# Layer-1 attention: adding the bias of V in VectorE's eviction instead of in PSUM by TensorE

## The chip, the cores and the metric

The kernel runs on one core of one Trainium2 chip. The metric is the device time of one execution in microseconds (us), as the median of several runs. The engines are called PE (TensorE), DVE (VectorE), ACT (ScalarE), POOL (GpSimd) and SP (SyncE, which here only issues DMAs).

## What is computed

The program is two pre-norm transformer layers, float32 throughout, on 8 sequences of 512 tokens with 128 features: attention and a mixture of experts, twice. The change is in the second attention:

```python
cp = leaky_relu(einsum('btd,cd->btc', representations, Wc) + bc)
q = cp[..., :128].reshape(B, T, 16, 8)
k = cp[..., 128:256].reshape(B, T, 16, 8)
v = cp[..., 256:].reshape(B, T, 16, 64)
attn = softmax(einsum('bqhd,bkhd->bhqk', q, k) / SCALE)
out = einsum('bhqk,bkhd->bqhd', attn, v).reshape(B, T, 1024)
proj = leaky_relu(einsum('btv,dv->btd', out, Wo) + bo)
```

The values V of one sequence are 512 tokens by 1024 columns, and `bc[256:]` is the bias of those 1024 columns. It lies along the free axis of the tile, so it differs from column to column and is the same on each partition.

## The kernel before

`attention1` writes the program of every engine out by hand. Each engine walks the same three loops: `time` from -2 to 8, `p` from 0 to 7 (pair of heads) and `v` from 0 to 3 (block of 128 tokens). One pass of `time` is called a turn here, and a step is written (p, v); a turn has 32 steps. Turn n does the scores, exponents and weighted sums of sequence n, and prepares the next ones: turns -2 and -1 only prepare.

In each step PE issues, in this order, the scores of the pair (`scores`, two 512-column bf16 matmuls, L1005), the same product again for the row maxima (`maxima`, two matmuls, L1016, into one of two `work` buffers), at most one auxiliary job (`aux`), and the weighted sum of V of two steps earlier (`values`, L1030). The list `AUX` fixes which auxiliary job sits in which step and for which sequence. All auxiliary jobs share a single PSUM bank, `AX1`: PE may start one only when the one before it has been read out (`aux_free`). The jobs that matter here are, in the order of one turn: SUM3 at (0,2), VB0 (0,3), MT1 (1,0), VB1 (1,1), VB2 (1,3), VB3 (2,1), SUM0 (2,2), ..., PJB (3,1) and (3,2), PTR (4,1), ..., XT (5,0), VA0 (5,1), Q (5,2), VA1 (5,3), K (6,0), VA2 (6,1), SUM2 (6,2), MT0 (6,3), VA3 (7,1), PJA (7,2) and (7,3), where PJ is the output projection that starts with `project`. VA and VB are the two halves (512 columns each) of V, four token blocks each, so there are 8 V jobs for each of 8 sequences: 64. The VA jobs run one turn ahead.

A V job of before is two products into `AX1`: `ones3` (3 x 128) times `BV` (the bias split into three bf16 parts, 3 x 512), L1071, and then `XT` times `WC` in float32, L1072, which the profile counts as two instructions. ACT copies the sum to `V` (L961); in the step after, DVE applies the leaky slope in SBUF (`leaky_values`, L841).

On DVE a step begins with `reduce` (L834, the row maxima of one `work` buffer, 128 x 1024). Behind it come, where a step has them: the leaky slope of the step before, `reciprocals` (L856, which waits for the sums of the softmax to come back from a DMA round trip; at v = 1 of odd p), `leaky_qk` (L845, at (6,1)), `rest_parts` (L850, at (6,3)), and last the eviction of this step's auxiliary job if it is DVE's (XT, SUM, PJB, PTR). POOL adds probabilities (L775), multiplies the context by the reciprocals (`normalise`, L783) and splits the maxima. SP's queue, in order, carries the restacking of Q and K for the next sequence (12 DMAs) and the softmax sums (`store_sums`, `fold_sums`, `store_recips`, `spread_recips`).

The split of the bias into parts happens once, at the head of the stage: SP loads it to one row, DVE splits it in four small instructions (L807 to L813) ahead of its first layer norm, and SP copies the parts to `BV`.

## Time and profile before

| | before |
|---|---|
| runs | 1784.54, 1778.50, 1775.39 us; median 1778.5 |
| the profiled execution's own time | 1784.97 us |
| its span in the profile | 1782.9 us, mean granted clock of PE 0.871 |
| layer-1 attention | from about 684 to about 1443 us of the span |
| busy over the span | PE 1336.1 us, DVE 927.1, ACT 787.3, POOL 808.1 |
| between 720 and 1430 us | PE issues 8 x 8 V jobs, DVE 256 reductions |

Times of the trace are counted from the start of its span. An instruction's row has its start, its duration, and in brackets the idle time of its engine before it and what ended that. A PE matmul's duration is longer than the distance to the next one, since they are pipelined: what a matmul costs PE is read from start to start.

### The profile page before, as it was taken

What the parts mean: (1) busy time and instruction counts of PE and PEld (TensorE: products, weight loads), DVE (VectorE), ACT (ScalarE), POOL (GpSimd) and SP (SyncE); (2) the same over time, 40 slices, a digit from 0 to 9 for tenths busy, and PEclk for the clock granted to TensorE, in tenths of its full rate; (3) what the DMA queues carried; (4) which work ended last, traced back from release to release, by engine and by line L of the source; (5) the groups of instructions that cost most, each with busy time, mean ns of one, the idle gap of its engine ahead of it and who ended that gap; (6) DMA issues with size and microseconds to landing.
All of it is one profiled execution on the core that took longest, in us unless ns stands there. A gap on an engine that the chain in (4) does not pass through costs nothing. (4 is left out here: it accounts for less than half of the span.)

```text
span 1782.9 us, 24615 instructions
## 1 busy us (share of the span) xinstructions
PE 1336.1 (75%) x8250; PEld 602.9 (34%) x8250; DVE 927.1 (52%) x1537; ACT 787.3 (44%) x1491; POOL 808.1 (45%) x854
## 2 busy tenths in 40 slices
PE   3588888988706951499999999999999950059891
PEld 1233433433505840122222222222222240058881
DVE  4466666665321225476867676767766233012223
ACT  1266666667202421166565656565656510024330
POOL 3133333333054430057676656576666704744441
PEclk9999989999557985599999999999999955579996
DMA  2332222230033742122221212121210103137665
GB/s 69 78 89 81 85 86 76 64 84 21 1 113 110 203 123 61 29 67 57 48 61 44 69 39 67 47 61 44 64 41 26 38 13 107 51 89 202 192 194 153
DMA packets 143405, 140.32 MB, mean 79 GB/s; under 512 B 23074, under 2 KB 117730, under 8 KB 140227
## 3 DMA queue, kind: packets, MB, share of 16 engines
q1 hardware_dynamic: 123522, 118.01, 24.9%
q0 software_dynamic: 7104, 14.66, 2.4%
q10 hardware_dynamic: 12672, 6.29, 1.3%
q8 instruction: 60, 0.98, 0.2%
q14 instruction: 47, 0.38, 0.1%
HBM read 97.65 MB, written 40.47 MB: 77 GB/s over the span
## 5 line engine op out<-in xcount | busy, mean ns | idle before, releaser
L834 DVE TENSOR_REDUCE A_neg_max<-A_work 128x2 f32<-128x1024 f32 x256 | 309.9, 1218 | 173.5 <-PE A_work L1016 173.0
L775 POOL TENSOR_TENSOR A_prob_sums<-A_probs 128x1024 f32<-128x1024 f32 x128 | 303.0, 2367 | 174.8 <-ACT A_probs L930 174.4
L930 ACT ACTIVATE A_probs<-A_scores 128x512 f32<-128x512 f32 x512 | 277.7, 596 | 177.7 <-PE A_scores L1005 173.9
L1030 PE MATMUL A_o<-A_probs,A_v 128*64 128x512 f32 x1024 | 279.3, 625 | 1.9 <-ACT A_ctxT L937 1.9
L1537 ACT ACTIVATE F_hT<-F_hp,F_w 128x256 f32<-128x256 f32 x252 | 105.5, 471 | 298.7 <-PE F_hp L1505 297.5
L332 ACT ACTIVATE A_probs<-A_scores 128x512 f32<-128x512 f32 (+1 forms) x384 | 179.6, 521 | 93.1 <-PE A_scores L403 93.0
L1597 POOL DMA_INDIRECT results<-F_ys,F_xs x126 | 121.6, 965 | 161.6 <-DVE F_ys L1560 141.0
L1494 PE MATMUL F_tp<-identf,F_xs 128*128 128x128 f32 x126 | 27.2, 302 | 170.9 <-DMA F_xs<-x_slots 170.6
L1016 PE MATMUL A_work<-k_stack,q_stack 48*128 48x512 bf16 x512 | 105.0, 395 | 44.4 <-DMA k_stack<-qk_scratch 32.1
L257 DVE TENSOR_REDUCE A_neg_max<-A_work 128x8 f32<-128x1024 f32 x64 | 78.4, 1225 | 113.8 <-PE A_work L421 112.6
L1505 PE MATMUL F_hp<-F_xsT,F_w 128*128 128x256 f32 x504 | 124.2, 391 | 0.0
L1515 PEld LDWEIGHTS F_yp<-F_w,F_hT 128*128 128x128 f32 x1008 | 122.1, 192 | 3.2
L1515 PE MATMUL F_yp<-F_w,F_hT 128*128 128x128 f32 x1008 | 122.4, 275 | 0.0
L403 PE MATMUL A_scores<-q_stack,k_stack 64*128 64x512 bf16 (+3 forms) x512 | 98.0, 324 | 24.2 <-DMA q_stack<-A_max_rows 11.7
L783 POOL TENSOR_TENSOR A_ctxT<-A_ctxT,A_recip 128x512 f32<-128x512 f32 x64 | 93.3, 1459 | 46.5 <-DMA A_recip<-A_recips 46.5
L1554 DVE TENSOR_TENSOR F_y_biased<-F_yp,F_b 128x256 f32<-128x256 f32 x63 | 26.8, 425 | 167.9 <-PE F_yp L1515 167.9
L1005 PE MATMUL A_scores<-q_stack,k_stack 64*128 64x512 bf16 x512 | 107.4, 392 | 0.0
L1587 POOL DMA_INDIRECT x_slots<-F_xn,F_slot x96 | 92.8, 967 | 29.6 <-issue 28.3
L1548 DVE COPY F_xsT<-F_tp 128x256 f32<-128x256 f32 x63 | 26.5, 421 | 150.9 <-PE F_tp L1494 149.9
L221 POOL TENSOR_SCALAR_AFFINE_SELECT A_probs<-A_probs 128x256 f32<-128x256 f32 x64 | 26.1, 408 | 171.4 <-ACT A_probs L332 171.4
L1005 PEld LDWEIGHTS A_scores<-q_stack,k_stack 64*128 64x128 bf16 x512 | 29.0, 93 | 211.1 <-issue 120.0
L1030 PEld LDWEIGHTS A_o<-A_probs,A_v 128*64 128x64 f32 x1024 | 51.2, 136 | 144.3 <-issue 104.8
(209 smaller groups left out, 2042.9 us busy)
## 6 DMA issues: line engine op xcount, KB each, us to landing
A_recip<-A_recips SPq DMA_DIRECT2D x64, 256.0 KB, 3.9
F_w<-in_L_ffn_w SPq DMA_DIRECT2D x63, 258.0 KB
F_w<-in_L_ffn_w SPq DMA_DIRECT2D x63, 256.0 KB
qk_scratch<-A_qk_parts SPq DMA_DIRECT2D x64, 192.0 KB, 3.2
x_slots<-zero SPq DMA_DIRECT2D x16, 520.0 KB, 3.6
F_xs<-x_slots SPq DMA_DIRECT2D x63, 130.0 KB
q_stack<-qk_scratch SPq DMA_DIRECT2D x32, 192.0 KB
k_stack<-qk_scratch SPq DMA_DIRECT2D x32, 192.0 KB
```

Of the source, the lines that this page charges most:

```text
L332: act.activation(PT[:, s % 4, half, at:at + width], S[:, half, 0:width], ACT.Exp, scale=scale).then_inc(exp_done, 1)
L403: i = pe.matmul(S[:, half, at:at + T - kt * P], KA[r:r + KZ, b % 2, p, kt * P:(kt + 1) * P], QA[r:r + KZ, b % 2, p, kt * P:T], start=True, ...
L775: pool.tensor_tensor(PS[:, s % 3, c], PT[:, n % RING], PT[:, n % RING + 1], ALU.add)\
L834: dve.tensor_reduce(M[:, g % 2, v, 2 * i:2 * i + 2], WORK[:, m % 2], AX.X, ALU.max, negate=True).then_inc(w_free, 1)
L930: act.activation(PT[:, n % RING, half, :], S[:, half, :], ACT.Exp, scale=scale).then_inc(exp_done, 1)
L1005: pe.matmul(S[:, half, :], KA[r:r + KZ, b % 2, p, v * P:(v + 1) * P], QA[r:r + KZ, b % 2, p, :], start=True, stop=True).then_inc(s_full, 1)
L1016: i = pe.matmul(WORK[:, m % 2, half, :], QA[r:r + KQ, b % 2, p, v * P:(v + 1) * P], KA[r:r + KQ, b % 2, p, :], start=True, stop=True)
L1030: i = pe.matmul(O[DV * half:DV * half + DV, :], V[:, kt, at:at + DV], PT[:, n % RING, half, :], start=(kt == 0), stop=(kt == TT - 1))
L1505: i = pe.matmul(HP[:, 2 * u + half, a * TS:(a + 1) * TS], W1[:, m, c * P:(c + 1) * P], XST[:, u, :], start=True, stop=True)
L1515: i = pe.matmul(YP[:, u, s * P:(s + 1) * P], HT[:, u, c, s * P:(s + 1) * P], W2[:, m, c, :], start=(c == 0), stop=(c == HC - 1))
L1537: act.activation(HT[:, u, c, :], HP[:, 2 * u + c // 2, (c % 2) * TS:(c % 2 + 1) * TS], func, bias=W1[:, m, H + c:H + c + 1]).then_inc(h_do ...
L1597: pool.indirect_dma_start(ybuf, bass.IndirectOffsetOnAxis(ap=XS[:, m, c, D:D + 1].bitcast(U32), axis=0), YS[:, u, c, :], None).then_inc(y_ ...
```

## The change

The bias is loaded once with each of its 1024 columns repeated on all 128 partitions (512 KB in float32, a fifth DMA behind the weights on SP's queue, and a fifth one that `weights` waits for). PE issues only the float32 product. DVE reads `AX1`, adds `BV` and writes `V`, in the place of the step where DVE's evictions stand; ACT does nothing for V. The split of the bias, its three small DMAs and two semaphores go.

```diff
-        BV = sb("b_v", [PARTS, 2, T], BF16)
-        ones3 = sb("ones3", [PARTS, P], BF16)
+        BV = sb("b_v", [P, 2, T])
...
-        LANDED = 16 * 4
+        LANDED = 16 * 5
...
-                sp.dma_start(BROW, w["bc"][256:].rearrange("(o h n) -> o h n", o=1, h=2)).then_inc(bias_in, 16)
...
-                sp.wait_ge(bias_step, 4)
-                for i in range(PARTS):
-                    sp.dma_start(BV[i:i + 1, :, :], BPARTS[:, i, :, :]).then_inc(ready, 16)
+                sp.dma_start(BV[:, :, :], w["bc"][256:].rearrange("(a h n) -> a h n", a=1, h=2)
+                             .broadcast_to([P, 2, T])).then_inc(weights, 16)
...
-                dve.wait_ge(bias_in, 16)
-                dve.tensor_copy(BPARTS[:, 0], BROW).then_inc(bias_step, 1)
-                dve.wait_ge(bias_step, 1)
-                dve.tensor_tensor(BROW, BROW, BPARTS[:, 0], ALU.subtract).then_inc(bias_step, 1)
-                dve.wait_ge(bias_step, 2)
-                dve.tensor_copy(BPARTS[:, 1], BROW).then_inc(bias_step, 1)
-                dve.wait_ge(bias_step, 3)
-                dve.tensor_tensor(BPARTS[:, 2], BROW, BPARTS[:, 1], ALU.subtract).then_inc(bias_step, 1)
...
+                def biased_values(name, b):
+                    t, half = int(name[2]), int(name[1] == "B")
+                    dve.wait_ge(aux_full, aux_turn[(name, b)] + 1)
+                    if b == 0:
+                        dve.wait_ge(weights, LANDED)
+                    if b >= 1:
+                        dve.wait_ge(pv_done, TT * (PAIRS * b if half else PAIRS * (b - 1) + 4))
+                    dve.tensor_tensor(V[:, t, half * T:(half + 1) * T], AX1[:, :], BV[:, half, :],
+                                      ALU.add).then_inc(aux_free, 1)
...
-                    if name == "XT":
+                    if name[0] == "V":
+                        biased_values(name, b)
+                    elif name == "XT":
...
-                        act.activation(V[:, t, half * T:(half + 1) * T], AX1[:, :], ACT.Copy).then_inc(aux_free, 1)
...
-                        pe.matmul(AX1[:, :], ones3[:, :], BV[:, half, :], start=True, stop=False)
                         i = pe.matmul(AX1[:, :], XT[:, b % 2, t * P:(t + 1) * P], WC[:, at:at + T],
-                                      start=False, stop=True)
+                                      start=True, stop=True)
```

On DVE, steps (6,1) to (7,1) of turn 0 read as follows before: the reduction and `leaky_qk` of (6,1), the reduction, the leaky slope of VA2 and the eviction of SUM2 of (6,2), the reduction and `rest_parts` of (6,3), and the reductions of (7,0) and (7,1) with the reciprocals. (Instructions of one kind in a row are one line with their count.)

```order
L834 TENSOR_REDUCE A_neg_max<-A_work 128x2
L845 SCALAR_TENSOR_TENSOR A_qk<-A_qk 128x1024
L834 TENSOR_REDUCE A_neg_max<-A_work 128x2
L841 SCALAR_TENSOR_TENSOR A_v<-A_v 128x512
L868 COPY A_sums<-A_aux 128x512
L834 TENSOR_REDUCE A_neg_max<-A_work 128x2
L850 TENSOR_TENSOR A_qk<-A_qk,A_qk_parts 128x1024
L834 TENSOR_REDUCE A_neg_max<-A_work 128x2 x2
L856 RECIPROCAL A_recip_fold<-A_sums_fold 128x16
```

The same steps of the changed kernel, whose lines are numbered anew (L817 is the reduction, L838 `leaky_qk`, L834 the leaky slope, L863 the eviction of SUM2, L843 `rest_parts`, L849 the reciprocals, and L827 the new addition):

```order
L817 TENSOR_REDUCE A_neg_max<-A_work 128x2
L838 SCALAR_TENSOR_TENSOR A_qk<-A_qk 128x1024
L827 TENSOR_TENSOR A_v<-A_aux,A_b_v 128x512
L817 TENSOR_REDUCE A_neg_max<-A_work 128x2
L834 SCALAR_TENSOR_TENSOR A_v<-A_v 128x512
L863 COPY A_sums<-A_aux 128x512
L817 TENSOR_REDUCE A_neg_max<-A_work 128x2
L843 TENSOR_TENSOR A_qk<-A_qk,A_qk_parts 128x1024
L817 TENSOR_REDUCE A_neg_max<-A_work 128x2 x2
L849 RECIPROCAL A_recip_fold<-A_sums_fold 128x16
L827 TENSOR_TENSOR A_v<-A_aux,A_b_v 128x512
```

The evictions of VA2 and VA3 now stand on DVE, VA2's behind `leaky_qk` and VA3's behind the reciprocals; before, both were on ACT's queue, behind the exponents of their step.

## Rows read from the trace of the kernel before

**Rows 1.** The page: busy tenths of PE in 40 slices.
```profile
PE   3588888988706951499999999999999950059891
```

**Rows 2.** Groups, 720 to 1430 us: count | busy us, mean ns | idle.
```profile
L1071 PE MATMUL A_aux<-A_b_v,A_ones 3*128 3x512 bf16 x64 | 25.0, 391 | 2.1 <-DVE A_xT L862 0.8 <-ACT A_qk L954 0.7
L841 DVE SCALAR_TENSOR_TENSOR A_v<-A_v 128x512 f32<-128x512 f32 x64 | 51.4, 803 | 0.0
L961 ACT ACTIVATE A_v<-A_aux 128x512 f32<-128x512 f32 x64 | 38.2, 597 | 67.5 <-PE A_aux L1072 67.5
```

**Rows 3.** Timeline of PE at VB0 of turn 6: start, duration, instruction.
```profile
1276.53 0.39 PE L1071 MATMUL A_aux<-A_b_v,A_ones 3*128 3x512 bf16 x1
1276.84 1.12 PE L1072 MATMUL A_aux<-A_w_c,A_xT 128*128 128x512 f32 x2
...
1279.44 0.61 PE L1054 MATMUL A_aux<-identb,A_max_parts 128*6 128x128 bf16 x8
```

**Rows 4.** Timeline of DVE beside it.
```profile
1276.63 1.23 DVE L834 TENSOR_REDUCE A_neg_max<-A_work 128x2 f32<-128x1024 f32 x1 [0.83 <-PE A_work L1016]
```

**Rows 5.** Line L871 (the addition in PJB): min/median/max ns.
```profile
L871 DVE TENSOR_TENSOR A_proj<-A_aux,A_proj_a x8: 673/683/692, 874.1 to 1440.8; 128x512 f32<-128x512 f32 x8
```

**Rows 6.** Timeline of DVE, steps (6,1) to (7,1) of turn 2.
```profile
989.38 3.39 DVE L845 SCALAR_TENSOR_TENSOR A_qk<-A_qk 128x1024 f32<-128x1024 f32 x1
...
993.83 0.68 DVE L841 SCALAR_TENSOR_TENSOR A_v<-A_v 128x512 f32<-128x512 f32 x1
994.42 0.68 DVE L868 COPY A_sums<-A_aux 128x512 f32<-128x512 f32 x1
...
996.16 2.87 DVE L850 TENSOR_TENSOR A_qk<-A_qk,A_qk_parts 128x1024 f32<-128x1024 f32 x1
998.95 2.34 DVE L834 TENSOR_REDUCE A_neg_max<-A_work 128x2 f32<-128x1024 f32 x2
1001.21 0.24 DVE L856 RECIPROCAL A_recip_fold<-A_sums_fold 128x16 f32<-128x16 f32 x1
```

**Rows 7.** Timeline of PE in the same steps: SUM2, MT0, PJA.
```profile
991.05 1.92 PE L1079 MATMUL A_aux<-A_prob_sums,A_ones 128*32 128x512 f32 x16
...
995.16 0.61 PE L1054 MATMUL A_aux<-identb,A_max_parts 128*6 128x128 bf16 x8 [0.63 <-DVE A_sums L868]
...
1001.81 1.98 PE L1037 MATMUL A_aux<-A_ctxT,A_w_oT 128*128 128x512 f32 x4
```

**Rows 8.** Line L845 (`leaky_qk`): min/median/max ns.
```profile
L845 DVE SCALAR_TENSOR_TENSOR A_qk<-A_qk x8: 1214/3383/3390, 698.5 to 1250.6; 128x1024 f32<-128x1024 f32 x8
```

**Rows 9.** Timeline of PE after a wait at (4,0) of turn 3.
```profile
1051.80 0.61 PE L1016 MATMUL A_work<-k_stack,q_stack 48*128 48x512 bf16 x2 [2.18 <-DVE A_neg_max L834]
...
1053.39 1.98 PE L1030 MATMUL A_o<-A_probs,A_v 128*64 128x512 f32 x4
...
1056.26 2.83 PE L1079 MATMUL A_aux<-A_prob_sums,A_ones 128*32 128x512 f32 x16
```

**Rows 10.** Windows: PE, PEld, DVE, ACT, POOL busy, granted clock, DMA share, GB/s.
```profile
1052.00:1056.00 4.00, 4.00 (x14) 1.14 (x12) 3.21 (x4) 0.59 (x1) 3.77 (x6) 0.50 0.00 0
```

**Rows 11.** Timeline of DVE at VB1, (1,1) of turn 4.
```profile
1111.99 0.25 DVE L856 RECIPROCAL A_recip_fold<-A_sums_fold 128x16 f32<-128x16 f32 x1 [2.34 <-DMA A_sums_fold<-A_sums]
```

**Rows 12.** Timeline of PE: the bias product of VB2, two steps later.
```profile
1112.96 0.38 PE L1071 MATMUL A_aux<-A_b_v,A_ones 3*128 3x512 bf16 x1
```

**Rows 13.** Timeline of POOL behind it, up to PJB.
```profile
1127.25 1.27 POOL L783 TENSOR_TENSOR A_ctxT<-A_ctxT,A_recip 128x512 f32<-128x512 f32 x1 [6.27 <-DMA A_recip<-A_recips]
```

**Rows 14.** Timeline of PE at PJB, (3,2) of turn 4.
```profile
1131.04 2.19 PE L1037 MATMUL A_aux<-A_ctxT,A_w_oT 128*128 128x512 f32 x4
```

**Rows 15.** Timeline of DVE at the head of the stage.
```profile
685.90 0.68 DVE L807 CAST A_ctxT<-A_ctxT 1x1024 bf16<-1x1024 f32 x1 [1.87 <-DMA A_ctxT<-in_L_attn_bc]
```

**Rows 16.** Timeline of PE at the head of the stage: the first Q.
```profile
692.77 2.08 PE L1065 MATMUL A_aux<-A_xT,A_w_c 128*128 128x512 f32 x2 [0.78 <-DVE A_xT L862]
```

**Rows 17.** DMA of the last weight, `w_oT` (512 KB), issued at 686.3.
```profile
DMA to landing us min/median/max: 5.4/5.4/5.4
```

More of the change, by code:

```diff
@@ L591, in attention1 @@
         AX1 = ps("aux", [P, T])
-        BROW = CT[0:1, 0:2, :]
-        BPARTS = CT[0:1, 2:5, :].bitcast(BF16).rearrange("o i (h n) -> o i h n", h=2)
         sums = [nc.dram_tensor(f"A1_sums{n}", [4, T], F32).ap() for n in range(GROUPS)]
         recips = [nc.dram_tensor(f"A1_recips{n}", [4, T], F32).ap() for n in range(GROUPS)]
-        bias_in = sem("bias_in")
-        bias_step = sem("bias_step")
         weights = sem("weights")
@@ L748, in _ @@
             def _(pool):
-                pool.memset(ones3[:, :], 1.0).then_inc(ready, 1)
                 pool.memset(ones[:, :], 1.0).then_inc(ready, 1)
@@ L955, in evacuate @@
                                        bias=BQK[:, a:a + 1]).then_inc(aux_free, 1)
-                    elif name[0] == "V":
-                        t, half = int(name[2]), int(name[1] == "B")
-                        act.wait_ge(aux_full, k + 1)
-                        if b >= 1:
-                            act.wait_ge(pv_done, TT * (PAIRS * b if half else PAIRS * (b - 1) + 4))
-                        act.activation(V[:, t, half * T:(half + 1) * T], AX1[:, :], ACT.Copy).then_inc(aux_free, 1)
                     elif name == "PJA":
@@ L1068, in aux @@
                         if name == "VA0" and b == 0:
-                            pe.wait_ge(ready, 16 * PARTS + 2)
+                            pe.wait_ge(ready, 1)
                         at = 256 + half * T
-                        pe.matmul(AX1[:, :], ones3[:, :], BV[:, half, :], start=True, stop=False)
                         i = pe.matmul(AX1[:, :], XT[:, b % 2, t * P:(t + 1) * P], WC[:, at:at + T],
-                                      start=False, stop=True)
+                                      start=True, stop=True)
                     elif name[0:3] == "SUM":
```

## The prediction

> **What bounds the kernel now.** The page comes first. From slice 17 on, PE is busy nine tenths or more in every slice of layer-1 attention [rows 1], so what is taken off PE there comes off the time, and what makes PE wait is added to it. The chain of waits at the end of the program lies in the last layer and says nothing here. So the question is not how much work the change removes, but whether the single auxiliary bank comes free in time once DVE, not ACT, empties it. I read the groups by line for the counts, then the timelines of PE and DVE side by side at each V step of a turn. The pattern repeats from turn to turn within a tenth of a microsecond.
>
> **What PE saves.** The bias product runs 64 times with a mean row of 391 ns [rows 2], but matmuls overlap: from its start at 1276.53 to that of the float32 product at 1276.84 PE loses 0.31 us, 0.32 in most turns [rows 3]. Turn -1, where PE waits for DVE anyway, holds four of the 64. The other 60 are worth 60 x 0.32 = 19.2 us if nothing else comes.
>
> **What the eviction costs.** ACT's copy takes 0.60 us [rows 2]. The trace of before has the operation that replaces it: the addition in PJB also reads the bank and one SBUF tile and writes SBUF, 128 x 512 in float32, and takes 0.68 us at the median, 0.673 to 0.692 over eight cases [rows 5]. I take 0.68 us. As an upper bound for one beside POOL I have 0.80 us, the mean of the leaky slope of the same size, which works on SBUF alone [rows 2]; it would add 0.12 us at each place below where DVE is late.
>
> The Trainium skill, SBUF — State Buffer, section "Who interferes with whom", says that a DVE instruction with at most one SBUF input and outside the two-port modes doesn't contend with GpSimd, while one with two SBUF inputs can block for the whole of GpSimd's instruction. By that rule the new addition stays at 0.68 and the sum is as below; the eight cases agree. With the other reading it would be about a microsecond more over all.
>
> **Where DVE is in time.** An ordinary V step, VB0 of turn 6: DVE's reduction runs from 1276.63 to 1277.86 [rows 4]. The float32 product ends at 1277.96 and without the bias 0.32 earlier, at 1277.64 [rows 3]. So the addition would run from 1277.9 to 1278.6, and the next job wants the bank at 1279.44 - 0.32 = 1279.12 [rows 3]. Half a microsecond is left. The whole 0.32 us is kept. VA0 and VA1 look the same in turns 0 to 6, VB0 to VB3 in turn 0, and VA2 and VA3 in turn 6, which prepares no further Q and K: 14 + 4 + 2 = 20 jobs, -6.4 us.
>
> **VB in turns 1 to 7.** Two things take back part of it. VB1 now stands behind the reciprocals, which wait for a DMA round trip: in turn 4 they end at 1112.24 [rows 11]. The round trip starts behind MT1, so VB0's saving moves it to 1111.92, and the bank comes free 0.7 us later, at 1112.62. VB2 started at 1112.96 [rows 12] and now wants to start at 1112.96 - 0.64 = 1112.32: PE waits 0.3 us. I take that for most turns, and about 1 us for turns 2 and 6, where the round trip is longer. Further on, POOL's `normalise` waits 6.27 us for the same round trip [rows 13], and the fourth product of PJB already waits for POOL: 2.19 us for four, where four take 1.98 [rows 14, 7]. The round trip moves by VB0's 0.32 us alone. PE can arrive earlier but not leave earlier. So in six turns I keep 0.32 us instead of 1.28, and in turn 7, with no restacking on SP's queue, all of it: -1.9 - 1.3 = -3.2 us. Turn 6 gets +1.2 us for its late round trip. Together -2.0 us. The bounds are -8 us (all kept) and +2 us.
>
> **VA2 and VA3 in turns 0 to 5: the place that decides.** DVE is busy without a gap from 988.2 us to 1001.45 in turn 2 [rows 6], just in step with PE. VA2's addition comes behind `leaky_qk`, which ends at 992.77 [rows 6]. So the bank is free at 993.5, while SUM2 started at 991.05 before [rows 7] and would now want to start at 990.7. PE stands still for 2.7 us. Step by step from there: SUM2 from 993.5, full at 995.4 (1.92 us), while DVE does the reduction and the leaky slope to 995.4 and evicts SUM2 until 996.1. PE does the values (1.0), scores and maxima (0.5) and reaches MT0 at 996.9 instead of 995.16 [rows 7]. DVE waits for those maxima until 997.05, reduces until 998.3, does `rest_parts` in 2.87 us until 1001.1, two reductions until 1003.3, the reciprocals until 1003.5 and VA3's addition until 1004.2. PJA then starts at 1004.2 instead of 1001.81 [rows 7]: +2.4 us in each of six turns, with both bias products' 0.64 us already in it. The lower bound is DVE's chain with just the two additions in it and no other wait: 1001.45 + 1.36 = 1002.8, +1.0 us. Behind PJA's start DVE catches up, as it had 0.5 us idle there.
>
> The stretch has a second price. At (4,0) of turn 3 PE idles 2.18 us for a reduction, and then runs at half clock: the granted clock is 0.50 over 1052 to 1056 [rows 10], so 1.2 of 2.4 GHz, and the four products of `values` take 1.98 us [rows 9] and SUM0 2.83, where 1.92 is what the same job takes at full clock [rows 9, 7]. The other two idle stretches of 2.2 us, in turns 2 and 4, are followed by half clock too, and none of the shorter ones is. The new idle time of 2.7 us is longer than these. I price it at +0.9 us a turn, the loss of one set of rows there (2.83 - 1.92), since DVE and not PE sets the pace in much of what follows. The dear end is 2.9 us, my estimate for all that ran slowly in turn 3 (7.2 us from 1051.80 to the next `values`, against 4.3 at full clock). The cheap end is nothing.
>
> Per turn +3.3 us, six turns +19.8 us; bounds 6 x 1.0 = +6 and 6 x 5.3 = +32 us.
>
> **Head and first turn.** DVE's layer norm stood behind the split of the bias: idle 1.87 us until 685.90, then four instructions to 689.8 [rows 15]. It can now start 5 us earlier. But the first Q at 692.77 [rows 16] also waits for the weights, of which the last landed at 686.3 + 5.4 = 691.7 [rows 17]. Behind it now come 512 KB more. In those 5.4 us the 640 KB ahead of `w_oT` landed too, so I estimate 5.4 x 512 / 1152 = 2.4 us for 512 KB, less 0.4 us for the load that is gone: 693.7, or +1.0 us. At the dear end the spread takes 5.4 us for itself, +3.9 us; at the cheap end it is hidden, -1.4 us, as the normalised input is ready early. In turn -1 DVE gains 0.9 us from shorter products and pays two additions: +0.5 us.
>
> **Sum.** -6.4 - 2.0 + 19.8 + 1.0 + 0.5 = +12.9 us. It is made against the profiled execution, 1784.97 us, which gives 1797.9; that execution lies 6.5 us above the median of the runs shown, so against 1778.5 the forecast is 1791 us, +0.7%. ACT loses 38 us of work; I cost that at nothing, since ACT waited for PE's products (67.5 us before these very copies [rows 2]) and PE not for ACT.
>
> **The rivals.**
>
> Rival 1, the same mechanism without the half clock. The stall at SUM2 is there, but dense products on both sides of it keep the clock up. Then the sum is -6.4 - 2.0 + 6 x 2.4 + 1.5 = +7.5 us, 1786 us, which can hardly be told from no change (a measurement of this kernel can tell about 0.5%, 9 us). With the low bound of the stretch it is about -1 us, 1778. For it: DVE could absorb part. Against it: three of three like stretches lost the clock.
>
> Rival 2, faster: `leaky_qk` gets short. It takes 3.38 us at the median but 1.21 in turn -2 [rows 8], where POOL does nothing beside it; in turn 2 POOL's addition starts 0.06 us ahead of it. If the shifted rhythm lets DVE go first, VA2's bank is free at 991.3, 0.6 us after SUM2 wants it, and `rest_parts` may shorten likewise. Then no stretch costs more than it saves: the six turns give about -0.3 each, -8.4 - 1.8 + 1.5 = -9 us, 1770 us; with PJB's wait shifted too it nears 1760. It decides from a `leaky_qk` below about 1.6 us. Against it: that start depends on the maxima and the exponents of (6,1), both in front of the removed product, so their distance should stay.
>
> The same page and section of the Trainium skill says that the order of issue decides which of the two engines blocks. That is Rival 2's mechanism, and by it 2.2 us of each stretch hang on 0.06 us.
>
> Rival 3, much slower: half clock at the dear price in every turn, and VB1's wait growing. -6.4 + 2 + 6 x 5.3 + 1.5 = +29 us, 1807 us.
>
> **Chances.** Forecast (1787.5 to 1800) 0.45; Rival 1, 0.30; Rival 2, 0.10; Rival 3, 0.15. The range runs from 1775, which takes in Rival 1 with its low bound, to 1804, near the dear end; it leaves out most of Rival 2 and half of Rival 3. Slower by over 0.5% is the forecast, Rival 3 and a small part of Rival 1: 0.62. Within 0.5%: most of Rival 1 and a little of Rival 2: 0.29. Faster: 0.09.
>
> **What would show it.** In the changed kernel's PE timeline a distance of 0 between maxima's 0.31 us and the float32 product in ordinary steps; an idle stretch of about 2.7 us ahead of SUM2 in turns 0 to 5, ended by DVE's addition, and half clock behind it; PJA about 2.4 us later or more against step (6,1); the addition's rows at 0.68 us; the first Q at 693 to 694.5. The prediction is wrong if `leaky_qk` reads 1.2 us, if SUM2 waits less than 1 us, or if the VB steps keep their whole gain.

## The result: slower by 1.5%, twice what was forecast

The changed kernel takes 1804.2 us at the median (1801.98 to 1817.69), the kernel before 1780.4 beside it: ratio 1.0151, 95% interval 1.0093 to 1.0209, so +23.8 us where +12.5 was forecast. It lies just above the top of the range. The profiled execution takes 1802.33 us, its span is 1800.6.

The profile page after: engines' busy time, and the slices of PE. Where [rows 1] has nines alone from slice 17 on (the first is slice 0), slices 19 and 25 now have an 8.

```profile
PE 1321.6 (73%) x8186; PEld 596.8 (33%) x8186; DVE 968.4 (54%) x1597; ACT 748.7 (42%) x1427; POOL 803.5 (45%) x853
...
PE   3588888888607941599899999899999951058991
```

The groups after, 720 to 1450 us, answer to [rows 2]: PE's wait for the new addition ahead of the SUM jobs, the leaky slope on V, and the addition.

```profile
L1067 PE MATMUL A_aux<-A_prob_sums,A_ones 128*32 128x512 f32 x512 | 67.4, 648 | 31.1 <-DVE A_v L827 25.8 <-DVE x L874 5.3
L834 DVE SCALAR_TENSOR_TENSOR A_v<-A_v 128x512 f32<-128x512 f32 x64 | 66.4, 1037 | 0.0
L827 DVE TENSOR_TENSOR A_v<-A_aux,A_b_v 128x512 f32<-128x512 f32 x64 | 42.6, 665 | 2.2 <-PE A_aux L1060 2.1
```

The slope is the surprise. Its instruction was not touched, and it grew from 51.4 us in [rows 2] to 66.4. By single lines (min/median/max ns) the addition is what [rows 5] promised, and `leaky_qk` is long as in [rows 8]:

```profile
L827 DVE TENSOR_TENSOR A_v<-A_aux,A_b_v x64: 620/676/692, 742.0 to 1392.5; 128x512 f32<-128x512 f32 x64
...
L834 DVE SCALAR_TENSOR_TENSOR A_v<-A_v x64: 675/683/2744, 743.8 to 1394.8; 128x512 f32<-128x512 f32 x64
...
L838 DVE SCALAR_TENSOR_TENSOR A_qk<-A_qk x8: 1215/3372/3374, 700.6 to 1267.7; 128x1024 f32<-128x1024 f32 x8
```

To see where time went I took, in both traces, the start of each step's scores on PE (256 steps of the turns 0 to 7) and the difference of each step's length, after minus before. Summed over turns, both traces of the changed kernel against the first trace of before:

| steps | after | after, second trace | forecast |
|---|---|---|---|
| (0,3) to (3,3): VB0 to VB3, PJB | +8.7 | +15.7 | -3.3 (turn 0: -1.3; the others: -2.0) |
| (4,0) to (4,2) | -11.4 | -11.4 | 0 |
| (4,3) to (5,3): VA0, VA1 | -4.4 | -4.4 | -4.5 |
| (6,1) to (7,2): VA2, VA3 | +22.6 | +21.3 | +19.2 (turns 0 to 5: +19.8; turn 6: -0.6) |

**The stretch (6,1) to (7,2)** went as forecast. PE and then DVE, turn 2, beside [rows 6, 7]: VA2's addition comes behind `leaky_qk`, and SUM2 waits 2.61 us for it.

```profile
1005.54 1.92 PE L1067 MATMUL A_aux<-A_prob_sums,A_ones 128*32 128x512 f32 x16 [2.61 <-DVE A_v L827]
...
1016.53 0.70 PE L1026 MATMUL A_aux<-A_ctxT,A_w_oT 128*128 128x512 f32 x1 [0.30 <-DVE A_v L827]
```

```profile
1001.51 3.37 DVE L838 SCALAR_TENSOR_TENSOR A_qk<-A_qk 128x1024 f32<-128x1024 f32 x1
1004.81 0.68 DVE L827 TENSOR_TENSOR A_v<-A_aux,A_b_v 128x512 f32<-128x512 f32 x1
```

The wait is 2.60 or 2.61 us in all of turns 0 to 5. In this turn and in turn 5 no half clock follows it (SUM2 takes 1.92 us) and the stretch is 2.60 us longer than before; in turns 0, 1, 3 and 4 half clock follows, SUM2 takes 3.64, 2.43, 3.58 and 2.52 us, and the stretch grows by 5.42, 4.19, 4.26 and 4.20.

**The VB steps.** DVE, POOL and PE of turn 1, steps (1,1) to (2,2):

```profile
861.11 0.25 DVE L849 RECIPROCAL A_recip_fold<-A_sums_fold 128x16 f32<-128x16 f32 x1 [2.87 <-DMA A_sums_fold<-A_sums]
861.28 0.63 DVE L827 TENSOR_TENSOR A_v<-A_aux,A_b_v 128x512 f32<-128x512 f32 x1
861.83 1.21 DVE L817 TENSOR_REDUCE A_neg_max<-A_work 128x2 f32<-128x1024 f32 x1
862.95 2.00 DVE L834 SCALAR_TENSOR_TENSOR A_v<-A_v 128x512 f32<-128x512 f32 x1
...
867.74 2.47 DVE L834 SCALAR_TENSOR_TENSOR A_v<-A_v 128x512 f32<-128x512 f32 x1
870.13 1.21 DVE L817 TENSOR_REDUCE A_neg_max<-A_work 128x2 f32<-128x1024 f32 x1
871.27 0.68 DVE L827 TENSOR_TENSOR A_v<-A_aux,A_b_v 128x512 f32<-128x512 f32 x1
```

```profile
862.05 2.35 POOL L767 TENSOR_TENSOR A_prob_sums<-A_probs 128x1024 f32<-128x1024 f32 x1 [1.97 <-ACT A_probs L925]
...
867.32 2.34 POOL L767 TENSOR_TENSOR A_prob_sums<-A_probs 128x1024 f32<-128x1024 f32 x1
```

```profile
872.00 3.30 PE L1067 MATMUL A_aux<-A_prob_sums,A_ones 128*32 128x512 f32 x16 [2.58 <-DVE A_v L827]
```

Each slope starts while POOL is at an addition of probabilities and ends 0.55 us behind POOL's end (862.05 + 2.35 = 864.40, and 862.95 + 2.00 = 864.95; then 869.66 and 870.21). So DVE loses 1.3 and 1.8 us, VB3's addition is late, and SUM0, which wants the bank, finds it taken. Behind this wait comes half clock: SUM0 takes 3.30 us here, where it takes 1.92 in the turns 3, 4 and 6. The two held slopes are those of VB1 and VB2. All eight slopes over 1.5 us have this pattern, in the turns 1, 3, 4 and 6, which are those where the VB steps got longer (+4.34, +2.84, +3.03, +1.85; in turns 2, 5 and 7 they got shorter by 1.07 to 1.27). The Trainium skill, SBUF — State Buffer, section "Who interferes with whom", says that an instruction of DVE with two SBUF inputs contends with one of GpSimd that reads SBUF, and that the one issued second waits. The trace agrees: the slopes are held, the additions, which read PSUM and one SBUF tile, stay below 0.70 us, though 45 of the 64 start beside an operation of POOL.

The kernel before has the same neighbours in the other order. Its DVE and POOL in turn 1, in a second trace of it:

```profile
846.77 0.25 DVE L856 RECIPROCAL A_recip_fold<-A_sums_fold 128x16 f32<-128x16 f32 x1 [2.84 <-DMA A_sums_fold<-A_sums]
...
848.02 0.68 DVE L841 SCALAR_TENSOR_TENSOR A_v<-A_v 128x512 f32<-128x512 f32 x1
```

```profile
848.38 2.54 POOL L775 TENSOR_TENSOR A_prob_sums<-A_probs 128x1024 f32<-128x1024 f32 x1 [2.28 <-ACT A_probs L930]
```

Counted from the reciprocals, the slope stood at +1.25 us and POOL's addition at +1.61. Now the slope stands at +1.84, since an addition came in ahead of it, and POOL's at +0.94. From 0.36 us ahead the slope fell to 0.90 us behind.

A held slope does less harm as long as ACT empties the bank. The kernel before has one over 1.5 us, VB1's in turn 6, and behind it PE waits 0.81 us for the reduction, SUM0 doesn't wait at all, and the VB steps of that turn are 1.0 us longer than those of its neighbours. DVE in the first trace of before:

```profile
1287.61 2.66 DVE L841 SCALAR_TENSOR_TENSOR A_v<-A_v 128x512 f32<-128x512 f32 x1
```

**At (4,0)** the wait of [rows 9] is gone in turn 3, and that too is this mechanism. PJB's slope (128 x 512, two SBUF inputs) stands ahead of the reduction that PE waits for. In the first trace of before it starts 0.58 us behind an addition of POOL and takes 2.32 us; in the changed kernel it takes 0.69 us, with POOL idle beside it:

```profile
1048.29 2.32 DVE L873 SCALAR_TENSOR_TENSOR A_proj<-A_proj 128x512 f32<-128x512 f32 x1
```

```profile
1047.71 2.35 POOL L775 TENSOR_TENSOR A_prob_sums<-A_probs 128x1024 f32<-128x1024 f32 x1 [1.52 <-ACT A_probs L930]
```

```profile
1063.60 0.69 DVE L868 SCALAR_TENSOR_TENSOR A_proj<-A_proj 128x512 f32<-128x512 f32 x1
```

Over the turns 1 to 5 of all sixteen traces of this document, the steps (4,0) to (4,2) take 10.5 us or more in each of the eleven cases where this slope takes over 2.1 us, and 7.5 to 9.1 us otherwise, but for two with half clock (11.0 and 10.9 us).

**The head.** The first Q starts here:

```profile
694.84 2.04 PE L1054 MATMUL A_aux<-A_xT,A_w_c 128*128 128x512 f32 x2 [6.04 <-DMA A_b_v<-in_L_attn_bc]
```

Counted from the first instruction of the stage that is 8.38 us, where it was 8.26 (8.64 and 8.28 in the second traces). The first scores of turn 0 come 1.4 us later than before in this pair of traces (74.4 to 73.0) and 1.0 us earlier in the other (72.7 to 73.7), so a price of the head below some 2 us isn't resolved.

### The profile page after: what moved, and what is told of

Read it like the earlier page. It is cut to its first block and busy times, and to the rows that moved or that the text cites. A ratio compares the mean times of both kernels' runs of the same rounds, so it can differ in the third digit from the quotient of the medians.

```text
span 1800.6 us, 24487 instructions
## 1 busy us (share of the span) xinstructions
PE 1321.6 (73%) x8186; PEld 596.8 (33%) x8186; DVE 968.4 (54%) x1597; ACT 748.7 (42%) x1427; POOL 803.5 (45%) x853
## 5 line engine op out<-in xcount | busy, mean ns | idle before, releaser
L817 DVE TENSOR_REDUCE A_neg_max<-A_work 128x2 f32<-128x1024 f32 x256 | 310.4, 1219 | 137.1 <-PE A_work L1005 136.2
```

The lines of the kernel that those rows point to most:

```text
L817: dve.tensor_reduce(M[:, g % 2, v, 2 * i:2 * i + 2], WORK[:, m % 2], AX.X, ALU.max, negate=True).then_inc(w_free, 1)
```

## The experiments

Fourteen runs follow, e0 to e13; e0 and e8 are the two kernels once more. Where the text says "VB steps" it means (0,3) to (2,2), and "stretch" (6,1) to (7,2), as the sum over turns against the first trace of before; "slopes" are the 64 leaky slopes on V. Ratios are to before on the same chip, with 95% intervals.

| kernel | ratio | VB steps | (2,3)-(3,3) | (4,0)-(4,2) | stretch | slopes, sum | over 1.5 us |
|---|---|---|---|---|---|---|---|
| before, second trace | | 0.0 | +0.4 | -6.2 | 0.0 | 51.4 | 1 |
| changed | 1.0151 | +7.9 | +0.7 | -11.4 | +22.6 | 66.4 | 8 |
| e0 changed again | 1.0145 | +15.1 | +0.6 | -11.4 | +21.3 | 69.6 | 10 |
| e1 no bias | 0.9923 | -5.8 | +6.0 | -11.3 | -2.5 | 57.8 | 3 |
| e2 VA2, VA3 as before | 1.0053 | +19.1 | -0.1 | -8.6 | 0.0 | 69.5 | 11 |
| e3 add ahead of leaky_qk | 1.0035 | +10.8 | -0.2 | -11.5 | -1.1 | 66.7 | 9 |
| e4 e3, VB as before | 0.9981 | +2.6 | +1.0 | -9.9 | -1.1 | 51.6 | 1 |
| e5 e3, slope on ACT | 0.9930 | -4.8 | +1.9 | -6.1 | -1.1 | 40.8 | 0 |
| e6 e3, reciprocals behind | 0.9983 | +6.3 | +1.7 | -11.5 | -1.8 | 62.1 | 6 |
| e7 e6, own semaphore | 0.9970 | +9.9 | +1.8 | -11.5 | -1.8 | 67.0 | 8 |
| e9 one-input max | 1.0052 | +4.3 | +0.2 | -7.8 | +17.8 | 49.3 | 8 |
| e10 slopes later | 1.0351 | +18.7 | +1.2 | -6.6 | +35.6 | 146.2 | 51 |
| e11 reduce for slope | 1.0044 | -6.5 | +1.1 | -7.6 | +23.0 | 43.2 | 0 |
| e12 slopes first | 0.9990 | -9.2 | +1.9 | -6.8 | +7.1 | 97.3 | 37 |
| e13 slopes of VB first | 0.9937 | -6.7 | +5.9 | -11.4 | -1.8 | 62.5 | 10 |

**The changed kernel again (e0).**

> The changed kernel once more, unaltered, to narrow the ratio and to see whether its step lengths repeat. Theory A (two places cost, SUM2 in turns 0 to 5 and VB1 to VB3 in turns 1, 3, 4 and 6) expects the stage to be longer than before by 16 to 18 us again, a ratio of 1.010 to 1.015, with SUM2's step longer by 2.7 us, or 4 to 5 us with half clock behind it. A rival that puts the difference down to chance states of the clock expects a ratio anywhere from 1.00 to 1.02 and other places.

1801.72 us, ratio 1.0145 (1.0112 to 1.0178). The ratio is as expected; the stage is 21.7 us longer than in the first trace of before, more than the 16 to 18 expected. The stretch repeats within 1.3 us; the VB steps cost 7 us more: ten held slopes for eight, now in the turns 1, 2, 3, 4 and 6, and half clock behind three of SUM0's waits (it takes 2.36, 2.36 and 3.32 us in the turns 2, 3 and 6) in place of one. The result stands, and the VB steps are the part that varies: a difference of a few us there, from one trace to another, shows nothing.

**The product's own price (e1): the kernel before without it, the bias left out.**

```diff
-                        pe.matmul(AX1[:, :], ones3[:, :], BV[:, half, :], start=True, stop=False)
...
-                                      start=False, stop=True)
+                                      start=True, stop=True)
```

> The kernel before without the 64 bias products, and nothing in their place: ACT still evicts, and the bias of V is left out of the result. It prices what PE saves. Theory: each V step is shorter by 0.32 us, but the gain behind VB1 to VB3 of turns 1 to 7 is partly lost at PJB, which waits for the DMA round trip of the softmax sums: 19 us less at most, 13 to 16 us if PJB takes it back. Rival (PE's product was hidden, or the round trip sets the turn): less than 5 us.

1765.09 us, ratio 0.9923 (0.9895 to 0.9951), -14 us. The saving that the forecast put at 19.2 us is real on PE, and 14 of it arrive when nothing is added on DVE. In the trace, (2,3) to (3,3) take 6.0 us back, where PJB waits for POOL (2.00 us in turn 5, with half clock behind it). In the turns 1, 3 and 6 VB1's slope is held, with no addition of V on DVE: POOL's additions alone come early enough for that. PE then waits 1.13 us for the reduction behind the slope, SUM0 doesn't wait, and the VB steps of these turns are 1.3 us longer than those of the turns 2, 4, 5 and 7.

**The place of the forecast undone (e2): the jobs VA2 and VA3 as before (bias product, ACT), the other six by DVE.**

```diff
+        ADDED = ('VB0', 'VB1', 'VB2', 'VB3', 'VA0', 'VA1')
...
-                    if name[0] == "V":
+                    if name in ADDED:
                         biased_values(name, b)
...
```

> The changed kernel, but VA2 and VA3 go as before in all turns: bias product on PE, copy on ACT. The bias is loaded both ways. Theory A (VA2's addition stands behind the long slope of Q and K and DVE is saturated from there to VA3): the steps (6,1) to (7,2) fall back to their length of before and the time falls by about 21 us against the changed kernel, to a ratio of 0.998 to 1.003. Rival (DVE's added load anywhere, 0.68 us per addition): a quarter of the additions less gives a quarter of the loss, 5 to 6 us less.

1789.06 us, ratio 1.0053 (1.0032 to 1.0075). Too slow for the expectation: the stretch is back to 0.0 in every turn, but the VB steps cost +19.1 us. Here the forecast's account first breaks, on a place it had priced at -2.

**VA2's addition ahead of `leaky_qk` (e3).**

```diff
-                            if (p, v) == (6, 1) and 0 <= time + 2 < B:
-                                leaky_qk(time + 2)
...
                             for name, b in aux_at(time, p, v):
                                 evacuate(name, b)
+                            if (p, v) == (6, 1) and 0 <= time + 2 < B:
+                                leaky_qk(time + 2)
```

> The changed kernel with one edit: in step (6,1) DVE does VA2's addition ahead of the slope of Q and K instead of behind it. Theory A: SUM2 no longer waits 2.6 us, half clock behind it goes too, the slope and all behind it on DVE come 0.7 us later; SUM2's step loses 2.7 to 5.3 us in each of six turns and MT0 or PJA take back 1 to 1.5 us: 12 to 18 us less than the changed kernel, a ratio of 1.000 to 1.006. Rival (the load counts, not the place): no change beyond 2 us.

1781.17 us, ratio 1.0035 (1.0011 to 1.0058), -20.5 us against the changed kernel, more than the 12 to 18 expected; neither MT0 nor PJA takes anything back. DVE and PE of e3, turn 2: `leaky_qk` is still held, and SUM2 doesn't wait.

```profile
986.38 0.68 DVE L827 TENSOR_TENSOR A_v<-A_aux,A_b_v 128x512 f32<-128x512 f32 x1
986.98 2.80 DVE L838 SCALAR_TENSOR_TENSOR A_qk<-A_qk 128x1024 f32<-128x1024 f32 x1
```

```profile
987.74 1.92 PE L1067 MATMUL A_aux<-A_prob_sums,A_ones 128*32 128x512 f32 x16
```

Moving two lines takes +22.6 us in the stretch to -1.1. The waits behind `leaky_qk` are shown to be the stretch's whole cost, half clock included.

**e3, with the VB jobs as before (e4).**

```diff
+        ADDED = ('VA0', 'VA1', 'VA2', 'VA3')
...
-                    if name[0] == "V":
+                    if name in ADDED:
                         biased_values(name, b)
...
```

> The VA jobs as in the changed kernel, with VA2's addition ahead of the slope of Q and K; the VB jobs as before, with product and copy. Theory B (in turns 1 to 7 the additions of VB push the leaky slopes of VB1 to VB3 against POOL's additions, which block them for up to 2.3 us, until SUM0 waits for VB3) expects the steps (0,3) to (2,2) back at their length of before, 8 to 15 us less than the changed kernel's, and with the 4.4 us kept at VA0 and VA1 a ratio of 0.991 to 0.998. Rival (what is lost there comes from elsewhere, such as the head or the round trip): the stretch stays long and the ratio is that of the changed kernel with the addition ahead, about 1.003.

1778.52 us, ratio 0.9981 (0.9955 to 1.0007). The VB steps are as before in turns 1 to 5 to 0.00 us, and so are the slopes (51.6 us). The +2.6 us of the table are +2.4 in turn 0, whose granted clock there is 0.87 for 0.98, and +0.2 in turns 6 and 7, where the one held slope has moved from the first to the second. So it is DVE's additions of VB that change them.

**e3, with the slope taken off DVE (e5): a plain Relu on ACT (slope 0.01 on V left out), in the step after, behind the exponents.**

```diff
-                    dve.scalar_tensor_tensor(of, of, 0.01, of, ALU.mult, ALU.max).then_inc(leaky, 1)
+                    act.activation(of, of, ACT.Relu).then_inc(leaky, 1)
...
```

> The changed kernel with VA2's addition ahead, and the leaky slope taken off DVE: ACT applies a plain Relu in SBUF in its place, so the slope 0.01 of negative values of V is left out of the result. DVE then has no operation with two SBUF inputs between VB0 and SUM0. Theory B: the stretch (0,3) to (2,2) keeps most of the products' 1.28 us in each turn, -5 to -9 us in all, where the same kernel with the slope on DVE has about +11; a ratio of 0.985 to 0.993. Rival (VB1's addition waits for the reciprocals, and that wait alone makes the stretch long): the stretch stays at +5 us or more.

1765.48 us, ratio 0.9930 (0.9900 to 0.9960). The VB steps go from +10.8 to -4.8 us, next to the -5 to -9 expected. But it takes the slopes' work off DVE together with their collisions, and can't tell those two apart.

**The additions ahead of the reciprocals too (e6), and beside that the spread bias under a semaphore of its own, so that Q doesn't wait for it (e7).**

```diff
-                            if v == 1 and group_after(s, 3) is not None:
-                                reciprocals(group_after(s, 3))
...
                                 evacuate(name, b)
+                            if v == 1 and group_after(s, 3) is not None:
+                                reciprocals(group_after(s, 3))
```

And e7 beside that:

```diff
-                             .broadcast_to([P, 2, T])).then_inc(weights, 16)
+                             .broadcast_to([P, 2, T])).then_inc(bias_in, 16)
...
-                        dve.wait_ge(weights, LANDED)
+                        dve.wait_ge(bias_in, 16)
...
```

> The changed kernel with VA2's addition ahead of the slope of Q and K, and in the three steps with reciprocals (VB1, VA0, VA3) the addition ahead of the reciprocals too. If the wait for the round trip at VB1 is what starts DVE's delay there (rival to theory B), the stretch (0,3) to (2,2) falls by 8 us or more. Theory B: VB1's own wait of 0.3 to 1 us goes, the slopes of VB1 to VB3 still meet POOL in some turns, 1 to 5 us less than with the reciprocals in front; a ratio of 0.998 to 1.003.

> The same, and the spread bias has a semaphore of its own, which only the first addition waits for, so that the first Q does not wait for its 512 KB. Expected at the head: first Q at about the time when the last weight lands, 2 to 3 us earlier than in the changed kernel, counted from the start of the stage, and the whole 2 to 3 us shorter. Rival (DMAs behind it set the head anyway): no change.

1776.71 us, ratio 0.9983 (0.9959 to 1.0007), and 1774.41, 0.9970 (0.9947 to 0.9993), which don't differ measurably. In both three turns still have VB steps 4.2 to 4.5 us longer, so VB1's place behind the reciprocals' DMA round trip, which the forecast looked at, is not what costs there. In e7 the first Q comes at 7.56 us from the stage's start, 0.85 us earlier than in e6 and not the 2 to 3 expected, and the first scores come no earlier (74.3 us to 71.8): what e7 was to gain at the head didn't show.

**The kernel before again (e8).**

> The kernel before, unchanged, in a second profiled execution, since all differences of step lengths so far are taken against one trace of it. Question: are the 2.2 us waits at steps (4,0) of turns 2 to 4, with the half clock behind them, a trait of the kernel or of that one execution, and is the 758.3 us from the stage's start to the last transposed projection typical? If typical: the wait in 2 to 4 turns, 753 to 760 us, and the steps of VB0 to VB3 and of the stretch (6,1) to (7,2) within 1 us per turn of the first trace but for one turn or two. If that execution was unlucky: about 11 us less at (4,0), and 745 to 749 us.

1773.33 us in one run; from its first instruction to the end of the last transposed projection the stage takes 753.8 us for 758.4. The VB steps and the stretch repeat within 0.05 us in each turn; what differs is (4,0) to (4,2) in the turns 3 to 5. PE at (4,0) of turn 3, and the windows 1046 to 1050 of e8 and, below, 1051.8 to 1059 of the first trace (columns as in [rows 10]):

```profile
1045.70 0.39 PE L1016 MATMUL A_work<-k_stack,q_stack 48*128 48x512 bf16 x2 [2.17 <-DVE A_neg_max L834]
...
1046.00:1050.00 4.00, 3.07 (x22) 1.02 (x24) 4.00 (x5) 1.57 (x3) 3.78 (x6) 1.00 0.00 0
```

```profile
1051.80:1059.00 7.20, 7.20 (x30) 1.84 (x30) 4.63 (x5) 1.68 (x3) 4.80 (x6) 0.56 0.00 0
```

The same wait of 2.2 us, once with full clock behind it and once with a drop to 1.2 of 2.4 GHz: the drop costs 1.91 us, though at full clock PE waits another 0.93 us ahead of SUM1. In turn 5 the same wait of 1.33 us stands in both traces, and 2.06 us lie between them (0.27 of it in a wait just ahead, 0.46 us for 0.19), with a granted clock of 0.82 over the 9 us behind it in the first and 1.00 in the second. In turn 2 wait and half clock are there in both. In turn 4 the wait is 1.33 us for 2.18, since PJB's slope isn't held this time (0.91 us for 2.28): the phase of the two engines differed in an unchanged kernel, worth 2.27 us. So of the -11.4 us of the changed kernel, 6.2 lay in that one trace of before and 5.2 are gained.

**The slope by an instruction with one SBUF input (e9): max(V, 0) in the changed kernel (slope 0.01 on V left out).**

```diff
-                    dve.scalar_tensor_tensor(of, of, 0.01, of, ALU.mult, ALU.max).then_inc(leaky, 1)
+                    dve.tensor_scalar(of, of, 0.0, None, ALU.max).then_inc(leaky, 1)
```

> The changed kernel with one instruction exchanged: the slope on V is max(V, 0) by an instruction that reads one SBUF input, in the place of max(0.01 V, V) that reads two (the slope 0.01 on V is left out). Everything else, the additions, the order of every engine and leaky_qk included, is as in the changed kernel. Theory (a DVE instruction with two SBUF inputs waits for the POOL instruction it meets): no slope on V takes more than 0.8 us, where 8 to 10 of them took over 1.5 us; PE no longer waits 2.5 us for VB3's addition ahead of SUM0; the steps (0,3) to (2,2) give back 12 to 20 us, those of (6,1) to (7,2) keep their +18 to +23, since leaky_qk is as it was. Time 1783 to 1791, ratio to before 1.001 to 1.006. Rival (DVE simply has too much to do there, the order being what it is): slopes shorter or not, the waits ahead of SUM0 stay in three turns or more, and the ratio stays at 1.009 or above.

1791.41 us, ratio 1.0052 (1.0032 to 1.0072): the ratio that was expected, and not for the reason. The VB steps are at +4.3 us, so they didn't give back the 12 to 20 expected. The instruction is short, 0.42 us, but was held as often as before (min/median/max, then DVE and POOL in turn 1):

```profile
L834 DVE TENSOR_SCALAR A_v<-A_v x64: 408/417/2521, 741.7 to 1384.2; 128x512 f32<-128x512 f32 x64
```

```profile
858.88 2.35 DVE L834 TENSOR_SCALAR A_v<-A_v 128x512 f32<-128x512 f32 x1
```

```profile
858.61 2.35 POOL L767 TENSOR_TENSOR A_prob_sums<-A_probs 128x1024 f32<-128x1024 f32 x1 [0.22 <-ACT A_probs L925]
```

It ends 0.28 us behind POOL (861.24 to 860.96). My theory as I had written it, that two SBUF inputs are what is needed to be held, is false. The same section of the Trainium skill counts the two-port modes of DVE, which a `tensor_scalar` from SBUF to SBUF can enter, among what contends; 0.42 us for 512 columns, where the slope takes 0.68, fits that. The run was no control. It is some 18 us faster than the changed kernel by the ratios; shorter slopes where nothing holds them and fewer drops of the clock (the stretch has half clock in two turns) go that way, but I didn't tell them apart.

**The slope exchanged for an instruction that isn't held (e11): a tensor_reduce over one element (slope on V left out).**

```diff
-                    dve.scalar_tensor_tensor(of, of, 0.01, of, ALU.mult, ALU.max).then_inc(leaky, 1)
+                    dve.tensor_reduce(of, of.rearrange("p (n k) -> p n k", k=1), AX.X, ALU.max).then_inc(leaky, 1)
```

> The changed kernel with the slope on V (two SBUF inputs, 0.68 us when nothing stops it) exchanged for a tensor_reduce over one element each, in place, which reads one SBUF input (V stays without its slope). In the run with max(V, 0) the one-input instruction took 0.39 us and was still held for up to 2.5 us, so it did not take the collision away; the maxima's reductions, TENSOR_REDUCE too, show 1.21 us in every row beside POOL's additions. Theory (what costs the steps of VB0 to VB3 is the time for which a slope is held by POOL): all 64 take 0.6 to 0.75 us, none is above 1; the steps (0,3) to (2,2) come to -0.5 to -1.3 per turn against before, in every turn from 1; the stretch (6,1) to (7,2), where leaky_qk is as in the changed kernel, keeps +16 to +23. Time 1779 to 1788, ratio 0.999 to 1.004. Rival (the additions and slopes are too much for DVE there, held or not): the reductions are short and the waits ahead of SUM0 stay in three turns or more; ratio 1.009 or above.

1786.93 us, ratio 1.0044 (1.0012 to 1.0076). This is the run that settles the VB steps. The duration is that of a free slope, and it is never held (line L834; the 0.39 us of the expectation should read 0.42); SUM0 starts without a wait in all eight turns (PE, turn 1):

```profile
L834 DVE TENSOR_REDUCE A_v<-A_v x64: 668/675/678, 746.2 to 1385.8; 128x512 f32<-128x512 f32 x64
```

```profile
867.49 1.92 PE L1067 MATMUL A_aux<-A_prob_sums,A_ones 128*32 128x512 f32 x16
```

With the same additions, the same order and the same work on DVE, the VB steps go to -6.5 us, where e1 without any additions has -5.8, and the stretch, where `leaky_qk` was left alone, keeps its +23.0. "Too much work for DVE" falls as an explanation of the VB steps.

**The other way about (e10): e7, with each slope on V two steps behind its product.**

```diff
-                            for name, b in aux_at(*step_before(time, p, v)):
+                            for name, b in aux_at(*step_before(time, p, v - 1)):
```

> The changed kernel with the add of VA2 ahead of leaky_qk, the additions ahead of the reciprocals, the bias under its own semaphore, and now each slope on V two steps behind its product in place of one: VB3's slope moves from the step of SUM0 to the one behind. POOL's additions start with the end of the exponentials of steps 1 and 3 and take 2.35 us, so slopes in the steps behind an odd one meet them, and two steps behind they meet their end. Theory (the slopes' meeting with POOL is what the steps of VB0 to VB3 lose): their sum falls from 62 us to 53 or less, those steps come to 0 to -5 us against before (they cost +6 to +10 without this), the time to 1764 to 1771, ratio 0.991 to 0.995. Rival (the waits come from elsewhere, or the slopes then meet normalise): the sum of the slopes stays at 60 or more and the ratio at 0.996 to 1.000.

1844.77 us, ratio 1.0351 (1.0318 to 1.0383). The guess on the phase was wrong, and it was a strong test of the mechanism. The line, and one pair of DVE and POOL in turn 1:

```profile
L835 DVE SCALAR_TENSOR_TENSOR A_v<-A_v x64: 678/2776/2847, 742.7 to 1438.9; 128x512 f32<-128x512 f32 x64
...
861.30 2.84 DVE L835 SCALAR_TENSOR_TENSOR A_v<-A_v 128x512 f32<-128x512 f32 x1
```

```profile
861.24 2.35 POOL L768 TENSOR_TENSOR A_prob_sums<-A_probs 128x1024 f32<-128x1024 f32 x1 [1.18 <-PE A_aux L1061]
```

Now 51 of 64 start just behind POOL. The slopes take 79 us more than in e7, and the kernel some 68 us (1.0351 to 0.9970 of 1780).

**The slopes ahead of the reduction (e12: e6 with all of them moved; e13: e6 with those of VB alone, whose lines these are).**

```diff
+                            for name, b in aux_at(*step_before(time, p, v)):
+                                if name[0:2] == "VB":
+                                    leaky_values(name, b)
                             pair = max_pair(time, p)
                             if pair is not None:
                                 reduce(m, pair, v)
                                 m += 1
                             for name, b in aux_at(*step_before(time, p, v)):
-                                if name[0] == "V":
+                                if name[0:2] == "VA":
                                     leaky_values(name, b)
```

> The kernel with the add of VA2 ahead of leaky_qk and the additions ahead of the reciprocals (ratio 0.998), with each slope on V ahead of the maxima's reduction of its step in place of behind it, so 1.2 us earlier. In the trace of the changed kernel each of the 8 held slopes starts 0.16 to 0.90 us behind POOL's addition; 1.2 us earlier it would start ahead of it. Theory: the sum of the 64 slopes falls from 62 us to 54 or less, the steps of VB0 to VB3 come to -9 to -3 us against before (+6 without this), the ratio to 0.988 to 0.995. Rival (the slope meets the tail of POOL's operation before, as in the run with slopes a step later, or the reduction 0.7 us later makes PE wait for A_work): the ratio stays at 0.997 or above, and the rows show which.

1780.41 us, ratio 0.9990 (0.9959 to 1.0020). The VB steps come to -9.2 us as expected, and the ratio doesn't: the slopes of VA now start behind POOL's operations (26 of the 32 are over 1.5 us, where e6 has none; 37 of 64 in all), and the stretch costs +7.1.

> The kernel with the add of VA2 ahead of leaky_qk and the additions ahead of the reciprocals, and the slopes of VB0 to VB3 alone ahead of the maxima's reduction of their step; the slopes of VA0 to VA3 stay behind it. With all slopes moved the steps of VB0 to VB3 came 9.2 us under before and those of (6,1) to (7,2) 7.1 us over it, against +6.3 and -1.8 with none moved. Theory (the two places are separate, and in each it is the place of the slope against POOL's additions that decides): -9 and -2 together, time 1762 to 1770, ratio 0.988 to 0.994. Rival (the waits only move on to the next place, as they did when all were moved): ratio 0.997 or above.

1772.09 us, ratio 0.9937 (0.9914 to 0.9961). The ratio is in the expected range, the time just above it. It is the fastest version with the whole computation; of the others only e7 has its interval below 1, by 0.3%. DVE of turn 1, and PE's SUM0: the slopes of VB1 and VB2, the two that were held in the changed kernel, go through, and SUM0 waits 0.77 us for VB3's addition in place of 2.5.

```profile
851.29 0.63 DVE L834 SCALAR_TENSOR_TENSOR A_v<-A_v 128x512 f32<-128x512 f32 x1
...
854.82 0.69 DVE L834 SCALAR_TENSOR_TENSOR A_v<-A_v 128x512 f32<-128x512 f32 x1
```

```profile
858.42 1.06 PE L1070 MATMUL A_aux<-A_prob_sums,A_ones 128*32 128x512 f32 x8 [0.77 <-DVE A_v L827]
```

Ten slopes are still over 1.5 us, three in turn 0 and VB0's in each of the turns 1 to 7, but SUM0 waits 0.77 us at most in any turn. Of the 13 us that the VB steps gain on e6, (2,3) to (3,3) takes 4.2 back: there PJB waits 0.49 to 1.54 us for POOL's `normalise` in six turns.

## Why the prediction was wrong, step by step

- **What PE saves, 0.32 us a job: right.** VA0 and VA1 give -0.63 us a turn in seven turns, -4.4 of the forecast -4.5.
- **The new addition at 0.68 us: right**, 0.676 at the median.
- **VB in turns 1 to 7: this step failed.** Forecast -2.0 us with +2 as its upper bound; measured +9.2 in the first trace and about +16 in the second. The step priced what the addition takes and what waits for the reciprocals' round trip; that wait, VB2's for VB1's addition, came at 0.23 to 0.97 us in four turns, the size that was forecast. It took over the leaky slopes at their old price, though in the turn shown the slope stands 0.6 us later on DVE and POOL's addition 0.7 us earlier. A slope that starts behind POOL's addition is held until 0.55 us behind its end; VB3's addition is then late, SUM0 waits 2.5 us, and half clock can follow. e11 shows that the additions without the holding cost nothing, and e1 and turn 6 of before that a held slope without the additions costs 1.0 to 1.3 us and doesn't reach SUM0: it takes both. e4 and e10 bear it out from both sides, e6 shows that it isn't the reciprocals. The rows to see it by were in [rows 2] (a mean of 803 ns over instructions of which most take 680) and in the rule that the text itself cites for the addition and then for `leaky_qk`, but not for the slopes.
- **VA2 and VA3 in turns 0 to 5: right mechanism and size.** PE idles 2.6 us ahead of SUM2 (forecast 2.7); +2.60 us a turn without half clock (forecast +2.4); in all +23.3 against +19.8, or 3.5 us short.
- **The half clock, mis-sized.** +0.9 us a turn was the mean over turns; it came in four turns of six, at +1.6 in three of them and +2.8 in one, 1.3 a turn (1.1 in the second trace, also in four of six). The like-for-like price at (4,0) is 1.8 to 1.9 us. Half clock behind SUM0's waits in the VB steps wasn't priced at all. The rule that it hung on, long waits lose the clock and short ones don't, was read from one trace with three of three; in the second trace of the same kernel one of two waits of 2.2 us lost it, and the first trace itself has half clock behind the wait of 1.33 us in turn 5, which the text passed over. It is a chance at each wait.
- **Head: +1.0 forecast for the first Q, +0.1 to +0.4 measured.** The +1.5 for head and first turn together can't be judged: the first scores come 1.4 us later in one pair of traces and 1.0 us earlier in the other.
- **What wasn't forecast at (4,0)**: -5.2 us, against the second trace of before (-11.4 against the first): PJB's slope is no longer held by POOL in turns 2 and 3. The forecast took the base for stable there.

Together, over the whole stage and against the second trace of before, which has less of half clock: +8.3 for (0,3) to (3,3), -5.2, -4.4, +22.6, +0.5 in the first three steps of turn 0 and +0.6 ahead of and behind the 256 steps. That is +22.4 us, and +26.3 for the second trace of the changed kernel, near the +23.8 of the medians. Ahead of the stage two executions of one kernel differ by up to 6.8 us, so the agreement is no finer than that.

Of rival 2 nothing came: `leaky_qk` stayed at 3.37 us (its two short rows in the trace of before, 1.23 and 1.21 us, are those of the turns -2 and -1). Rival 3's 1807 us lies near the measured time by luck: it had the dear price in every turn of the stretch (+32 us; measured +23.3) and nothing for the slopes.

## What to carry to other kernels

When an instruction goes into an engine's stream, price again what stands behind it: an unchanged instruction of DVE that meets one of POOL cost 0.7 or 2.7 us here, by which of the two started first. A mean above the commonest duration in a group of equal instructions is the sign of it; read min, median and max of such a line, and for each long one look up what the other engine had started just before. Put the short operation that frees a shared buffer ahead of long ones in its step, and put the collision-prone one where the other engine idles.

## What the runs showed of the hardware

- A held DVE instruction ends a fixed time behind POOL's, whatever it had waited: 0.55 us for the slope in all eight cases of the changed kernel, 0.28 us for the one-input max in all eight of e9. Its row shows the wait as duration, not as idle time.
- The short form isn't the safe one: max from SBUF to SBUF takes 0.42 us and is held up to 2.52, the reduction over single elements takes 0.68 and was never held in 64.
- The layer norm's instructions (a `tensor_scalar` from SBUF to SBUF, two of them together 0.59 us) are held likewise, 3.44 us in the pair that starts 0.23 us behind POOL's addition (2.21 us for the first; the second, 1.30 us, meets `normalise`). The second trace of before, turn 4:

```profile
1119.19 0.59 DVE L821 TENSOR_SCALAR A_xn<-x,mean_var,rstd 128x128 f32<-128x128 f32 x2
...
1121.10 3.44 DVE L821 TENSOR_SCALAR A_xn<-x,mean_var,rstd 128x128 f32<-128x128 f32 x2
```

```profile
1120.87 2.35 POOL L775 TENSOR_TENSOR A_prob_sums<-A_probs 128x1024 f32<-128x1024 f32 x1
```

- POOL's side is held too: its addition that starts 0.36 us behind a slope takes 2.54 us for 2.35.
- Equal waits of PE (2.17 and 2.18 us, or 1.33 and 1.33) are followed by half clock in one execution and not in another of the same kernel, and of six waits of 2.6 us in the changed kernel four were.
